# Graph attention with layer norm, one core: the weight product M from split parts alone, ten warm-up products, and both low parts of x for group 0 on VectorE

### What is the reference?

```python
output = jnp.einsum('bni,io->bno', x, weight)
q = jnp.einsum('bni,io->bno', x, wq)
k = jnp.einsum('bni,io->bno', x, wk)
alpha = jnp.einsum('bno,bmo->bnm', q, k)
alpha = jnp.maximum(alpha, 0.0) * (adj != 0)
alpha = softmax(alpha, axis=1)
y = layernorm(x + jnp.einsum('bnm,bmo->bno', alpha, output))   # over the last axis, eps 1e-5
```

### What was edited?

M is summed over all four chunks from high and low parts; the plain fp32 products are gone. Chunk 0 of the weights is split in two halves of 512 columns, the wk half first. TensorE takes a chunk's hi*hi products as soon as its high part is there, and then the eight with a low part; in the last chunk the three products of one bank follow each other. There are ten warm-up products in place of eight. Both low parts of x for group 0 are made by VectorE, and GpSimd's first sums for group 1 wait for them. Chunks 2 and 3 of w are split later, after the first projected q, and ScalarE's split of x for group 1, part 0, moves behind `split_t(1, 1)`.

```diff
@@ -14,7 +14,7 @@
 PACK = 4
 HALF = P // 2
 EPS = 1e-5
-WARM_UP = 8
+WARM_UP = 10
 RING = 7
 COLS = 8
 SCRATCH = 1024
@@ -119,8 +119,8 @@
         minus_half = sb("minus_half", [P, 1], F32)
 
 
-        wqk_hi = sb_at("wqk_hi", [P, CH - 1, 2 * D], F32R, T_BASE)
-        wqk_lo = sb_at("wqk_lo", [P, CH - 1, 2 * D], F32R, T_BASE + 4 * (CH - 1) * 2 * D)
+        wqk_hi = sb_at("wqk_hi", [P, CH, 2 * D], F32R, T_BASE)
+        wqk_lo = sb_at("wqk_lo", [P, CH, 2 * D], F32R, T_BASE + 4 * CH * 2 * D)
         wqk_raw = sb_at("wqk_raw", [P, CH, 2 * D], F32, TMP_BASE - 4 * 2 * N * 2)
         w_raw = sb_at("w_raw", [P, CH, D], F32, V_BASE)
         xT_raw1 = sb_at("xT_raw1", [P, CH, PACK, P], F32, ROWS_BASE + 4 * 3 * D)
@@ -158,7 +158,6 @@
         constants_set = sem("constants_set")
         wqk_hi_done = sem("wqk_hi_done")
         wqk_lo_done = sem("wqk_lo_done")
-        m_begun = sem("m_begun")
         m_summed = sem("m_summed")
         m_hi_done = sem("m_hi_done")
         m_lo_done = sem("m_lo_done")
@@ -245,13 +244,10 @@
 
         def wait_x_lo(eng, g, part):
 
-
-            if g == 0 and part == 0:
-                eng.wait_ge(x_lo_done, 1)
-            elif g < 2:
-                eng.wait_ge(x_lo_early, 2 * g + part)
+            if g < 2:
+                eng.wait_ge(x_lo_early, 2 * g + part + 1)
             else:
-                eng.wait_ge(x_lo_done, 2 * (g - 1) + part)
+                eng.wait_ge(x_lo_done, 2 * (g - 2) + part + 1)
 
         def wait_t_lo(eng, g, part):
             reached(eng, t_lo_done, 2 * (g - 1) + part + 1 if g else 0)
@@ -373,19 +369,25 @@
             for n in range(WARM_UP):
                 nc.tensor.matmul(vs_psum[:, 0, 0:D], warm[:, 0:P], warm[:, :], start=True, stop=True)
 
-            pe.wait_ge(wqk_loaded[0], 16)
+            def add_to_m(c, i, a, b):
+                return nc.tensor.matmul(m_banks[i], a[:, c, i * P:(i + 1) * P], b[:, c, D:2 * D],
+                                        start=(c == 0 and a is not wqk_lo and b is not wqk_lo),
+                                        stop=(c == CH - 1 and a is wqk_lo))
+
+
+            for c in range(CH - 1):
+                pe.wait_ge(wqk_hi_done, c + 2)
+                for i in range(CH):
+                    add_to_m(c, i, wqk_hi, wqk_hi)
+                pe.wait_ge(wqk_lo_done, c + 2)
+                for i in range(CH):
+                    add_to_m(c, i, wqk_hi, wqk_lo)
+                    add_to_m(c, i, wqk_lo, wqk_hi)
+            pe.wait_ge(wqk_lo_done, CH + 1)
             for i in range(CH):
-                mm = nc.tensor.matmul(m_banks[i], wqk_raw[:, 0, i * P:(i + 1) * P], wqk_raw[:, 0, D:2 * D],
-                                      start=True, stop=False)
-            mm.then_inc(m_begun, 1)
-            for j in range(CH - 1):
-                pe.wait_ge(wqk_lo_done, j + 1)
-                for i in range(CH):
-                    for n, (a, b) in enumerate(((wqk_hi, wqk_hi), (wqk_hi, wqk_lo), (wqk_lo, wqk_hi))):
-                        mm = nc.tensor.matmul(m_banks[i], a[:, j, i * P:(i + 1) * P], b[:, j, D:2 * D],
-                                              start=False, stop=(j == CH - 2 and n == 2))
-                    if j == CH - 2:
-                        mm.then_inc(m_summed, 1)
+                add_to_m(CH - 1, i, wqk_hi, wqk_hi)
+                add_to_m(CH - 1, i, wqk_hi, wqk_lo)
+                add_to_m(CH - 1, i, wqk_lo, wqk_hi).then_inc(m_summed, 1)
 
             def project(o):
 
@@ -630,18 +632,25 @@
                 nc.scalar.activation(x_rows[:, E % RING, :], x_rows[:, E % RING, :], ACT.Identity,
                                      bias=shift[:, c:c + 1], scale=rstd[:, c:c + 1]).then_inc(y_done, 1)
 
-            for j in range(CH - 1):
-                act.wait_ge(wqk_loaded[j + 1], 16)
-                nc.scalar.activation(wqk_hi[:, j, :], wqk_raw[:, j + 1, :], ACT.Copy).then_inc(wqk_hi_done, 1)
+            act.wait_ge(wqk_loaded[0], 16)
+            nc.scalar.activation(wqk_hi[:, 0, D:2 * D], wqk_raw[:, 0, D:2 * D], ACT.Copy).then_inc(wqk_hi_done, 1)
+            nc.scalar.activation(wqk_hi[:, 0, 0:D], wqk_raw[:, 0, 0:D], ACT.Copy).then_inc(wqk_hi_done, 1)
+            for c in range(1, CH):
+                act.wait_ge(wqk_loaded[c], 16)
+                nc.scalar.activation(wqk_hi[:, c, :], wqk_raw[:, c, :], ACT.Copy).then_inc(wqk_hi_done, 1)
             for part in range(2):
                 split_x(0, part)
             for i, m in enumerate(m_banks):
                 act.wait_ge(m_summed, i + 1)
                 nc.scalar.activation(m_hi[:, i, :], m, ACT.Copy).then_inc(m_hi_done, 1)
-            act.wait_ge(w_loaded, 16)
-            for c in range(CH):
+
+            def split_w(c):
+                act.wait_ge(w_loaded, 16)
                 nc.scalar.activation(moving_hi[:, c, 0:4, :], w_raw[:, c, :].rearrange("p (k n) -> p k n", n=P),
                                      ACT.Copy).then_inc(w_hi_done, 1)
+
+            split_w(0)
+            split_w(1)
 
             act.wait_ge(m_lo_done, CH)
             nc.scalar.activation(m_sum[:, 0:2, :], q_psum[:, :, 2 * P:4 * P], ACT.Copy).then_inc(m_copied, 1)
@@ -662,9 +671,11 @@
                 if u == 0:
                     split_q0(0)
                     split_t(1, 0)
-                    split_x(1, 0)
+                    split_w(2)
+                    split_w(3)
                     split_q0(1)
                     split_t(1, 1)
+                    split_x(1, 0)
                     split_q0(2)
                     split_x(1, 1)
                     split_q0(3)
@@ -748,8 +759,9 @@
                     wait_raw(pool, g)
                     if g == 1:
 
-                        pool.wait_ge(m_begun, 1)
-                        pool.wait_ge(wqk_lo_done, 1)
+
+                        pool.wait_ge(wqk_lo_done, 3)
+                        wait_x_lo(pool, 0, 1)
                     reached(pool, t_hi_done, 2 * (g - 1))
                     wait_t_lo(pool, g - 1, 1)
                     to, a, b = t_sum[:, T_AT[5], :, :], block_of(raw, 0, 1), block_of(raw, 0, 0)
@@ -790,7 +802,6 @@
 
             nc.gpsimd.memset(minus_half[:, :], -0.5).then_inc(constants_set, 1)
             pool.wait_ge(constants_set, 1)
-            split_x(0, 0)
             for n in range(4):
                 sum_t(1, n)
 
@@ -983,18 +994,28 @@
                                         ALU.mult, ALU.mult).then_inc(shift_done, 1)
 
             nc.vector.memset(warm[:, :], 0.0).then_inc(warm_set, 1)
-            for j in range(CH - 1):
-                dve.wait_ge(wqk_hi_done, j + 1)
-                nc.vector.tensor_tensor(wqk_lo[:, j, :], wqk_raw[:, j + 1, :], f32(wqk_hi[:, j, :]),
+
+            def split_weights(n, c, columns):
+                dve.wait_ge(wqk_hi_done, n)
+                nc.vector.tensor_tensor(wqk_lo[:, c, columns], wqk_raw[:, c, columns], f32(wqk_hi[:, c, columns]),
                                         ALU.subtract).then_inc(wqk_lo_done, 1)
+
+            split_weights(1, 0, slice(D, 2 * D))
+            split_weights(2, 0, slice(0, D))
+            for c in range(1, CH):
+                split_weights(c + 2, c, slice(0, 2 * D))
+            split_x(0, 0)
             split_x(0, 1)
             for i, m in enumerate(m_banks):
                 dve.wait_ge(m_hi_done, i + 1)
                 nc.vector.tensor_tensor(m_lo[:, i, :], m, f32(m_hi[:, i, :]), ALU.subtract).then_inc(m_lo_done, 1)
-            for c in range(CH):
+            def split_w(c):
                 dve.wait_ge(w_hi_done, c + 1)
                 nc.vector.tensor_tensor(moving_lo[:, c, 0:4, :], w_raw[:, c, :].rearrange("p (k n) -> p k n", n=P),
                                         f32(moving_hi[:, c, 0:4, :]), ALU.subtract).then_inc(w_lo_done, 1)
+
+            split_w(0)
+            split_w(1)
 
             def split_q0(o):
                 dve.wait_ge(q0_hi_done, o + 1)
```

### What does the profiler show before the change?

The page is one execution under the profiler, slowest core; times in us unless marked ns, Lnnn a source line. Parts: engine busy times, 40 slices in busy tenths (PEclk is TensorE's granted clock), DMA queues, the critical chain, the costliest instruction groups (busy, mean ns, idle before and its releaser), DMA issues.

```text
span 869.9 us, 13912 instructions
## 1 busy us (share of the span) xinstructions
PE 863.3 (99%) x4909; PEld 788.1 (91%) x4909; DVE 605.1 (70%) x1593; ACT 495.8 (57%) x948; POOL 649.0 (75%) x481
## 2 busy tenths in 40 slices
PE   9999999999999999999999999999999999999997
PEld 6989899898998989999898998989989899998997
DVE  5866757677676776767767676776767667677686
ACT  5755746556465554655647465564655546556453
POOL 4998877878778778787778778787787887877531
PEclk9999999999999999999999999999999999999999
DMA  8242625336152351624426253361524516244141
GB/s 317 74 154 74 216 75 164 104 106 210 49 183 84 124 192 50 214 92 124 152 83 208 75 170 98 107 208 49 188 80 128 187 59 207 100 127 140 37 146 49
DMA packets 47013, 113.10 MB, mean 130 GB/s; under 512 B 5216, under 2 KB 5472, under 8 KB 42720
## 3 DMA queue, kind: packets, MB, share of 16 engines
q1 hardware_dynamic: 46944, 112.22, 39.7%
HBM read 78.64 MB, written 33.55 MB: 129 GB/s over the span
## 4 chain that ended last, share of the span: by engine, by line
PE 99%; DVE 0%; issue 0%; POOLq 0%; POOL 0%; DVEq 0%
PE vs_psum L472 30%; PE vs_psum L488 21%; PE vs_psum L463 19%; PE q_psum L463 15%; PE out_psum L505 3%; PE out_psum L500 3%; PE out_psum L508 3%; PE vs_psum L398 1%; PE q_psum L385 0%; PE out_psum L385 0%; PE out_psum L503 0%; PE vs_psum L374 0%; PE q_psum L378 0%; PE out_psum L378 0%; DVE stats L968 0%
## 5 line engine op out<-in xcount | busy, mean ns | idle before, releaser
L741 POOL TENSOR_TENSOR x_lo<-xT_raw,x_hi 128x1024 fp32r<-128x1024 f32 x61 | 145.9, 2402 | 82.1 <-ACT x_hi L574 61.9
L772 POOL TENSOR_TENSOR t_lo<-t_sum,t_hi 128x1024 fp32r<-128x1024 f32 x62 | 148.1, 2400 | 37.9 <-ACT t_hi L582 37.9
L630 ACT ACTIVATE x_rows<-x_rows,shift,rstd 128x512 f32<-128x512 f32 x126 | 102.8, 817 | 126.1 <-DVE shift L982 126.0
L472 PE MATMUL vs_psum<-moving_hi,x_hi 128*128 128x384 f32 x512 | 171.7, 335 | 0.0
L472 PE MATMUL vs_psum<-moving_lo,x_hi 128*128 128x384 f32 x512 | 171.5, 335 | 0.0
L472 PE MATMUL vs_psum<-moving_hi,x_lo 128*128 128x384 f32 x512 | 171.4, 335 | 0.0
L778 POOL TENSOR_TENSOR moving_lo<-tmp,moving_hi 128x512 fp32r<-128x512 f32 (+1 forms) x96 | 119.1, 1263 | 40.1 <-ACT moving_hi L595 40.1
L488 PE MATMUL vs_psum<-moving_hi,x_lo 128*128 128x256 f32 x512 | 144.5, 282 | 0.0
L488 PE MATMUL vs_psum<-moving_lo,x_hi 128*128 128x256 f32 x512 | 144.3, 282 | 0.0
L488 PE MATMUL vs_psum<-moving_hi,x_hi 128*128 128x256 f32 x512 | 143.6, 281 | 0.0
L595 ACT ACTIVATE moving_hi<-tmp 128x512 fp32r<-128x512 f32 (+1 forms) x128 | 77.6, 609 | 75.3 <-DVE tmp L883 74.9
(11 more groups left out here) (138 smaller groups left out, 1993.0 us busy)
## 6 DMA issues: line engine op xcount, KB each, us to landing
xT_raw<-xT SPq DMA_DIRECT2D x32, 1024.0 KB, 5.5
x_rows<-rows SPq DMA_DIRECT2D x128, 256.0 KB, 3.7
y_rows<-x_rows SPq DMA_DIRECT2D x127, 256.0 KB, 2.9
adj<-adjT SPq DMA_DIRECT2D x32, 256.0 KB, 4.2
wqk_raw<-wqkT SPq DMA_DIRECT2D x4, 512.0 KB, 5.1
w_raw<-w SPq DMA_DIRECT2D x1, 1024.0 KB, 12.3
y_rows<-x_rows SPq DMA_DIRECT2D x2, 128.0 KB, 1.9
```

The source lines that it names most:

```text
L472: mm = nc.tensor.matmul(vs_psum[:, E % 2, V0:V0 + LEFT], data[:, slot, i, E % PACK, :], mov[:, i, 0:3, :], start=(n == 0), stop=(n == 3 * ...
L630: nc.scalar.activation(x_rows[:, E % RING, :], x_rows[:, E % RING, :], ACT.Identity, bias=shift[:, c:c + 1], scale=rstd[:, c:c + 1]).then_ ...
L741: nc.gpsimd.tensor_tensor(x_lo[:, g % 3, 2 * part:2 * part + 2, :, :], xT_raw[:, 2 * part:2 * part + 2, :, :], f32(x_hi[:, g % 3, 2 * part ...
L772: nc.gpsimd.tensor_tensor(t_part(t_lo, u, g, 2 * part), t_sum[:, 2 * part:2 * part + 2, :, :], f32(t_part(t_hi, u, g, 2 * part)), ALU.subt ...
```

### What were the times without the change?

| what | value |
|---|---|
| time, median of 3 runs | 871.83 us (871.22 to 871.95) |
| profiled execution: its own time | 872.06 us |
| profiled execution: its span | 869.9 us |
| TensorE (PE) busy | 863.3 us, 99% of the span |
| VectorE (DVE) busy | 605.1 us, 70% |
| ScalarE (ACT) busy | 495.8 us, 57% |
| GpSimd (POOL) busy | 649.0 us, 75% |
| chain of work that ended last | PE 99% |
| longest wait of PE in the first 50 us | 1.2 us, for the warm-up operand |
| PE busy in the last 10 us (860 to 870) | 4.51 us |

### What was expected?

TensorE, busy 863.3 of 869.9 us, was taken to set the end. M would end at 5.77 + 1.18 + 10.3 = 17.25 us, against 17.23, so no change: 871.8 us, range 870.9 to 873.0.

### What happened to the run time?

Change in run time: +0.12%.

| what | before | changed |
|---|---|---|
| time, median of 22 runs | 871.74 us (871.19 to 872.26) | 872.72 us (872.25 to 873.20) |
| profiled execution: its own time, span | 872.06, 869.9 us | 872.29, 870.5 us |
| first weight load of `project` | 17.23 us | 16.50 us |
| first weight load of `right(0)` | 30.27 us | 30.20 us |
| start of TensorE's last product | 864.13 us | 864.01 us |

The changed kernel takes 1.0012 times as long (95% interval 1.0007 to 1.0018), about 1 us more. Set against the landmarks this is odd: TensorE's last product and the last store's issue are 0.12 us earlier, and yet the end is later.

What follows compares the result with a forecast made beforehand.

Steps and rivals of the forecast that it cites:

- no change: Whole kernel: the forecast sum, 871.8 us, with chance 0.84 of staying within 0.2%.
- the sum: TensorE's start-up: dearer fp32 block against twelve replacing products that start 1.2 us later; M ends at 17.25 against 17.23 us.
- TensorE sets the end and waits for nothing in the kernel before: Whole kernel: TensorE is busy 863.3 of 869.9 us, waiting for nothing apart from its start and last few microseconds.
- So only the length of TensorE's start-up up to the first projection can move the end: TensorE's start: only its length up to the first projection, at 17.23 us before, can move the end.
- The later halves of w are due only by 28 us and are off the path: Splits of w: the later halves are needed only by 28 us, so they do not affect the end.
- M begins near 5.77 us: Start of M: its first product needs both halves of the high part, whose two copies take about 1.15 us.
- The speed doubles near 6.95 us, so M ends at 17.25 us: M on TensorE: 2.7 products at 0.43 us, then 45.3 at 0.227; ends at 17.25 us against 17.23.
- if it doubles at once, 0.6 us is saved: M on TensorE: speed doubling at once saves 0.6 us; faster by over 0.2% had chance 0.06.
- The feared way to be slower: TensorE's start: gap before M or lighter products delay speed doubling; three microseconds make 873.4 us; slower by over 0.2%: 0.10.

### Why was the prediction wrong: a fetch in the last store and a wait behind w, together larger than the start-up's gain?

The prediction was that nothing changes: 871.8 us, with 84% on less than 0.2% either way. The changed kernel took 872.72 us against 871.74, 0.12% more, which is inside that band but clear of the noise and so not the forecast "no change". That it stayed inside is luck: errors offset each other, 1.35 us of loss that the sum did not hold against a start-up shorter than it said (16.73 us on average up to `project`, not 17.25).

**The main cause.** Two losses, each of about 0.7 us, stand against a gain of 0.4 us. (`project` is TensorE's first stage behind M and makes q of group 0; `right(0)` is a later stage of its start, which reads the low part of all of q of group 0.)

- *An instruction fetch among the last store's packets, about 0.7 us.* The change adds three instructions to VectorE's program. Its last 8 KB instruction fetch then no longer falls behind the end of the kernel (871.54 us) but at 868.46 us, while the last store is under way. Eight 1 KB packets of the store come out behind it, 0.042 us apart, and SyncE's final wait is 2.1 us in place of 1.4. From TensorE's last product to the end it takes 6.43 to 6.72 us in all four profiled executions with such a fetch, and 5.79 to 5.80 in the four without. With 24 more idle VectorE instructions in the changed kernel the fetch moved to 859.88 us, the wait went back to 1.4 us, and the time from 872.72 to 871.95 us (the kernel before took 871.74 and 871.63 us beside them). With three such instructions alone in the kernel before, the fetch and the 0.7 us of wait appeared there (871.96 us, by itself not surely above the 871.63 beside it), and with 24 they went again (871.44 us).
- *TensorE's wait at `right(0)`, 0.67 us.* The splits of chunks 2 and 3 of w, moved behind the first part of q, take 2.6 us each on VectorE there and make the last low part of q late. From the first product of `project` to that of `right(0)` it takes 13.04 us in all three executions with the old start-up and 13.70 or 13.71 in the three profiled with the new one and w split late. With only the splits of chunks 2 and 3 of w put back, it was 13.04 us again, and the kernel took 872.15 us.
- *The gain, about 0.44 us.* `project` began at 17.23, 16.91 and 17.37 us with the old start-up (mean 17.17) and at 16.50, 16.95, 16.83, 16.79 and 16.56 us with the new one (mean 16.73). The two groups touch, so the size is rough.

Sum: 0.7 + 0.67 - 0.44 = 0.9 us, measured 1.0. No third place is left: from the first product of `right(0)` to TensorE's last product all eight profiled executions take 833.8 to 833.9 us. With both losses taken out the kernel took 871.16 us, 1.38 us below the changed kernel on the same chip and 0.49 below the kernel before. That is about the gain alone, though the interval of this last ratio (0.9985 to 1.0002) just reaches no difference.

Point by point:

- *TensorE sets the end and waits for nothing in the kernel before.* Right for the kernel before.
- *So only the length of TensorE's start-up up to the first projection can move the end.* This step failed, twice. A chain without slack says what ended last, not what lies close behind it: before, the last low part of q was ready at 29.85 us and `right(0)` began at 30.27, 0.42 us of slack. TensorE's lead did not use this up, as q itself came earlier with it: with the splits of w put back the two were at 29.42 and 29.83 us. The moved splits did. And behind TensorE's last product lies the tail (last product at 864, end at 870), which no step of the sum looked at, because the diff does not touch it.
- *The later halves of w are due only by 28 us and are off the path.* True of w itself, which was ready at 27.03 us. Wrong of VectorE's program order: behind the moved subtractions stand the low parts of q. ScalarE had the high part of the last of them done at 28.40 us, and VectorE began its low part only at 29.47, 1.07 us later, where before it was 0.03 (29.13 and 29.16). In their new place the subtractions of w ran beside GpSimd's low parts of t and took 2.6 us each in place of 1.0. The kernel before had rows to see it in: VectorE's low part of x took 2.65 us while GpSimd made the other one, against 1.23 for a subtraction of the same size without it:

```profile
6.91 1.23 DVE L988 TENSOR_TENSOR wqk_lo<-wqk_raw,wqk_hi 128x1024 fp32r<-128x1024 f32 x1 [5.78 <-ACT wqk_hi L635]
13.07 2.65 DVE L877 TENSOR_TENSOR x_lo<-xT_raw,x_hi 128x1024 fp32r<-128x1024 f32 x1 [2.22 <-ACT x_hi L574]
12.24 2.39 POOL L741 TENSOR_TENSOR x_lo<-xT_raw,x_hi 128x1024 fp32r<-128x1024 f32 x1 [11.41 <-ACT x_hi L574]
```

- *M begins near 5.77 us.* Right: 5.70, and 5.64 to 5.96 over the five executions of the new start-up.
- *The speed doubles near 6.95 us, so M ends at 17.25 us.* Mis-sized. In the changed kernel TensorE was fast before M began, so the 1.18 us that the prediction gave to 2.7 slow products was about 0.6 too much, and M ended at 16.50 us. Over the five executions M took 10.79 to 11.19 us, against 11.48 in the prediction. The chance of this ("if it doubles at once, 0.6 us is saved") was named but not taken.
- *The feared way to be slower*, that TensorE speeds up later, did not happen in any run.

The slow subtractions of w are what the Trainium skill, "SBUF — State Buffer", section "SBUF: two separate sides", describes: one port pair, shared by VectorE and GpSimd, is held for a whole instruction by whichever starts first, and "the other fully blocks"; a VectorE instruction with two SBUF inputs contends for it with a GpSimd one that reads SBUF. The trace agrees: both subtractions of w end 0.55 us behind the end of a GpSimd one, while the low parts of q, with one input in PSUM, took 0.68 us beside the same GpSimd work before. The kernel was not run with GpSimd's work moved away from there, so this cause of the 2.6 us is read from the traces and not tested by itself.

### What carries over to other kernels?

Before calling a move free, look up what stands behind the moved instruction in its engine's program and what the other engine reads at that time; where VectorE and GpSimd both subtracted from SBUF here, VectorE stood still and took 2.6 us in place of 1.0. Read the distance between two landmarks (here 13.04 against 13.71 us) rather than their times, since a spread of 0.4 us at the start drops out of it. When a change moves every landmark one way and the end another, look in the DMA record behind the last instruction: three instructions more or less can put an instruction fetch in front of the last store, and idle instructions that move the fetch away again are a test of it.

### What did the runs show of the hardware?

**An instruction fetch can hold up a store's packets.** The page of the changed kernel counts the same fetches as before plus the one that came inside the span (30 before):

```profile
q8 instruction: 39, 0.64, 0.3%
q14 instruction: 31, 0.25, 0.1%
```

Packets of queue 14 are of 8 KB, those of queue 8 of 16 KB, by the packet record. In the four executions with the fetch in the last store its packet took 0.52 to 0.79 us; one at 859.88 us, with no data packets beside it, took 0.54. The fetch at 868.46 us came 1.2 us behind the end of VectorE's last subtract-and-scale, when VectorE had nothing left to compute. The Trainium skill, "Runtime: NRT & Kernel Launch", section "Instruction fetch mechanics", says that the sequencer "drives its own DMA queue to fetch the next page while executing the current one", in blocks of 16 KiB, and calls the cost mostly hidden. That more VectorE instructions move a packet of queue 14 (from 868.46 to 859.88 us with 24 more) agrees with fetches through a DMA queue. The blocks on that queue were of 8 KB here. The fetch at 859.88 us cost nothing that can be seen, which agrees with "mostly hidden"; the one in the last store cost 0.7 us.

In all four of those executions the first of the store's last eight packets starts within 0.01 us of the end of the fetch. Eight is one DMA engine's share of a store of 128 rows of 1 KB over 16 engines, so fetch and late packets were probably on one engine; the record does not name it. The Trainium skill, "DMA: Bandwidth & Descriptors", section "Queues, rings and completion order", has each DMA engine take turns between its queues a whole packet at a time. That fits one 8 KB packet going ahead of eight small ones; why all eight stood behind it was not tried.

**TensorE's pace at the start varies by execution.** The granted clock reads 1.00 in every stretch of the first 60 us, yet products of 512 columns come 0.43 us apart (the 1.2 GHz level) and later 0.227 (the 2.4 GHz level). In the kernel before the change-over lay between 6.47 and 7.14 us; with three idle VectorE instructions more, between 5.64 and 6.36. In the changed kernel it lay before 4.85 us in one execution, so that the ten warm-up products took 4.04 us, and in another (24 idle VectorE instructions more) they took 4.45 us and the first four loads of M were still 0.30 us apart:

```profile
5.64 0.50 PEld L373 LDWEIGHTS q_psum<-wqk_hi 128*128 128x128 f32 x2 [0.92 <-ACT wqk_hi L637]
6.24 0.54 PEld L373 LDWEIGHTS out_psum<-wqk_hi 128*128 128x128 f32 x2
6.82 0.19 PEld L373 LDWEIGHTS q_psum<-wqk_lo,wqk_hi 128*128 128x128 f32 x1
```

In all four TensorE had been busy without a pause from 1.19 us up to the change-over. This spread, with that of the start of M (5.70 and 5.90 us), moved the start of `project` from 16.50 to 16.95 us between two executions of the same changed kernel, so a single profile does not settle a difference of that size. What sets the moment was not tried.
